# A graph-attention kernel whose last chunk of 25 slots is worked in steps of 16 and 9

## What was changed

The last chunk (t = 124) covers slots 0 to 15, and a further step (t = 125) covers slots 16 to 24 of the same loaded buffers. Each of the two has its own arithmetic, emptying and store. The last 9 gathers count on a semaphore of their own. Buffers of a short step are packed: `narrow` takes the first elements of the flat buffer. The loops of POOL, DVE and ACT leave their last two steps unrolled. All other chunks keep their shapes.

```diff
+CUT = 16
+    STEPS = T + 1
+        def slots_of(t):
+            if isinstance(t, int) and t >= T - 1:
+                return (0, CUT) if t == T - 1 else (CUT, CHUNK)
+            return 0, CHUNK
+        def narrow(ap, slots):
+            return flat(ap)[:, 0:H * slots].rearrange("p (h s) -> p h s", h=H)
             def store_running(t, b, before):
                 sp.wait_ge(dump_ready, t + 1)
-                sp.dma_start(running_v[:, bass.ds(t * (CHUNK * RW), CHUNK * RW)],
-                             dump[:, b, :, :].rearrange("p c w -> p (c w)")).then_inc(dumped[b], 16)
+                lo, hi = slots_of(t)
+                at = min(t, T - 1) * CHUNK if isinstance(t, int) else t * CHUNK
+                sp.dma_start(running_v[:, bass.ds((at + lo) * RW, (hi - lo) * RW)],
+                             dump[:, b, 0:hi - lo, :].rearrange("p c w -> p (c w)")).then_inc(dumped[b], 16)
             pairwise(sp, T, load_chunk, store_running, lag=2)
+            store_running(T, T % 2, T // 2)
-            sp.wait_ge(terms_ready, T)
+            sp.wait_ge(terms_ready, STEPS)
             def gather_chunk(t, b, before):
-                for c in range(CHUNK):
+                last = isinstance(t, int) and t == T - 1
+                for c in range(CUT if last else CHUNK):
                     gather(rows[:, b, c, :], table, src_c[:, b, c:c + 1]).then_inc(rows_in[b], 16)
+                for c in range(CUT if last else CHUNK, CHUNK):
+                    gather(rows[:, b, c, :], table, src_c[:, b, c:c + 1]).then_inc(end_in, 16)
-            pairwise(pool, T, gather_and_seed)
-            pool.wait_ge(dumped[0], 16 * ((T + 1) // 2))
-            pool.wait_ge(dumped[1], 16 * (T // 2))
+            pairwise(pool, T, gather_and_seed, after=2)
+            pool.wait_ge(dumped[0], 16 * ((STEPS + 1) // 2))
+            pool.wait_ge(dumped[1], 16 * (STEPS // 2))
-            pairwise(act, T, weights, empty)
+            pairwise(act, STEPS, weights, empty, after=2)
             def chunk(t, b, before):
+                lo, hi = slots_of(t)
+                n = hi - lo
+                slots = n + 1
                 at_least(dve, summed, t)
+                if n < CHUNK:
+                    dve.memset(keep_t[:, :, 0], 0.0)
+                    dve.memset(fade_t[:, :, 0], 0.0)
...
                 dve.wait_ge(added, t + 1)
-                dve.wait_ge(rows_in[b], 16 * CHUNK * (before + 1))
+                if part:
+                    dve.wait_ge(end_in, 16 * (CHUNK - CUT))
+                elif n < CHUNK:
+                    dve.wait_ge(rows_in[src_b], 16 * (CHUNK * came + CUT))
+                else:
+                    dve.wait_ge(rows_in[src_b], 16 * CHUNK * (came + 1))
...
-            pairwise(dve, T, chunk)
+            pairwise(dve, STEPS, chunk, after=2)
```

More of the change, by code:

```diff
@@ L209, in gnn_kernel @@
         run_seed_in, staged, seed_out, seeds_ready = sem("run_seed_in"), sem("staged"), pair("seed_out"), sem("seeds_ready")
-        src_in, dstc_in, seed_in, feat_in, rows_in = pair("src_in"), pair("dstc_in"), pair("seed_in"), pair("feat_in"), pair("rows_in")
+        src_in, dstc_in, seed_in, feat_in, rows_in, end_in = pair("src_in"), pair("dstc_in"), pair("seed_in"), pair("feat_in"), pair("rows_in"), sem("end_in")
         carries, scores_ready, kept, seeded, tgt_filled, added, scored, leaked, floored, topped = (
@@ L257, in gnn_kernel, with flat, flat4, narrow4 @@
         assert NG % 2 == 0
+        def slots_of(t):
+            if isinstance(t, int) and t >= T - 1:
+                return (0, CUT) if t == T - 1 else (CUT, CHUNK)
+            return 0, CHUNK
+        def flat(ap):
+            return ap.rearrange("p h s -> p (h s)")
+        def flat4(ap):
+            return ap.rearrange("p h w s -> p (h w s)")
+        def narrow(ap, slots):
+            return flat(ap)[:, 0:H * slots].rearrange("p (h s) -> p h s", h=H)
+        def narrow4(ap, slots):
+            return flat4(ap)[:, 0:H * HW * slots].rearrange("p (h w s) -> p h w s", h=H, w=HW)
         @block.sync
@@ L568, in exps @@
             def exps(t, b):
+                lo, hi = slots_of(t)
                 act.wait_ge(expo_ready, t + 1)
-                act.activation(expd[:, :, :], expo[:, 0, :, :], ACT.Exp)
-                act.activation(share, expo[:, 1, :, :], ACT.Exp).then_inc(exps_ready, 1)
+                act.activation(narrow(expd[:, :, :], hi - lo), narrow(expo[:, 0, :, :], hi - lo), ACT.Exp)
+                act.activation(narrow(share, hi - lo), narrow(expo[:, 1, :, :], hi - lo), ACT.Exp).then_inc(exps_ready, 1)
             def widen(t, b):
+                lo, hi = slots_of(t)
+                slots = hi - lo + 1
                 act.wait_ge(fade_ready, t + 1)
                 at_least(act, summed, t - 1)
-                act.activation(fade_w[:, b, :, :, :], fade[:, b, :, None, :].to_broadcast([P, H, HW, SLOTS]), ACT.Copy).then_inc(fade_wide, 1)
+                act.activation(narrow4(fade_w[:, b, :, :, :], slots), narrow(fade[:, b, :, :], slots)[:, :, None, :].to_broadcast([P, H, HW, slots]),
+                               ACT.Copy).then_inc(fade_wide, 1)
             def empty(t, b, before):
+                lo, hi = slots_of(t)
+                slots = hi - lo + 1
                 act.wait_ge(summed, t + 1)
                 at_least(act, dumped[b], 16 * before)
-                act.activation(dump[:, b, :, 0:W].rearrange("p c (h w) -> p h w c", h=H), sums[:, b, :, :, 1:SLOTS], ACT.Copy)
-                act.activation(dump[:, b, :, W:RW].rearrange("p c h -> p h c"), top[:, b, :, 1:SLOTS], ACT.Copy).then_inc(dump_ready, 1)
+                act.activation(dump[:, b, 0:hi - lo, 0:W].rearrange("p c (h w) -> p h w c", h=H), narrow4(sums[:, b, :, :, :], slots)[:, :, :, 1:slots], ACT.Copy)
+                act.activation(dump[:, b, 0:hi - lo, W:RW].rearrange("p c h -> p h c"), narrow(top[:, b, :, :], slots)[:, :, 1:slots], ACT.Copy).then_inc(dump_ready, 1)
             def weights(t, b, before):
@@ L761, in scan @@
                 return dve.tensor_tensor_scan(dst_ap, factors, plus, 0.0, ALU.mult, combine)
[L763 to L767, removed]
             def chunk(t, b, before):
-                at_least(dve, summed, t)
[L772 to L778, removed]
+                lo, hi = slots_of(t)
@@ new lines, in chunk @@
+                n = hi - lo
+                slots = n + 1
+                part = isinstance(t, int) and t == T
+                src_b = (T - 1) % 2 if part else b
+                came = (T - 1) // 2 if part else before
+                old = slots_of(t - 1)[1] - slots_of(t - 1)[0] if isinstance(t, int) and t else CHUNK
+                keep_t, seed_t, tgt_t = (narrow(ap[:, :, :], slots) for ap in (keep, seed_s, tgt_s))
+                tgt_old = narrow(tgt_s[:, :, :], old + 1)
+                att_t, expd_t, share_t = narrow(att[:, :, :], n), narrow(expd[:, :, :], n), narrow(share, n)
@@ new lines, in chunk @@
+                att_st, fade_t, terms_t = narrow(att_s[:, :, :], slots), narrow(fade[:, b, :, :], slots), narrow4(terms, slots)
+                expo_t = [narrow(expo[:, i, :, :], n) for i in range(2)]
+                top_t, top_old = narrow(top[:, b, :, :], slots), narrow(top[:, 1 - b, :, :], old + 1)
+                sums_t, sums_old = narrow4(sums[:, b, :, :, :], slots), narrow4(sums[:, 1 - b, :, :, :], old + 1)
+                at_least(dve, summed, t)
+                if n < CHUNK:
+                    dve.memset(keep_t[:, :, 0], 0.0)
+                    dve.memset(fade_t[:, :, 0], 0.0)
@@ new lines, in chunk @@
+                dve.wait_ge(dstc_in[src_b], 16 * (came + 1))
+                dve.tensor_tensor(keep_t[:, :, 1:slots], dst_c[:, src_b, None, lo + 1:hi + 1].to_broadcast([P, H, n]),
+                                  dst_c[:, src_b, None, lo:hi].to_broadcast([P, H, n]), ALU.is_equal).then_inc(kept, 1)
+                dve.wait_ge(seed_in[src_b], 16 * (came + 1))
+                dve.tensor_copy(seed_t[:, :, 0], tgt_old[:, :, old])
+                dve.tensor_copy(seed_t[:, :, 1:slots], seed_c[:, src_b, lo:hi, :].rearrange("p c h -> p h c")).then_inc(seeded, 1)
@@ L779, in chunk @@
                 dve.wait_ge(seeded, t + 1)
                 dve.wait_ge(kept, t + 1)
-                scan(flat(tgt_s[:, :, :]), flat(keep[:, :, :]), flat(seed_s[:, :, :]), ALU.add).then_inc(tgt_filled, 1)
+                scan(flat(tgt_t), flat(keep_t), flat(seed_t), ALU.add).then_inc(tgt_filled, 1)
                 dve.wait_ge(tgt_filled, t + 1)
-                dve.wait_ge(scores_ready, t + 1)
-                dve.tensor_tensor(att[:, :, :], banks[:, 7, SCORES:SCORES + CHUNK * H].rearrange("p (c h) -> p h c", h=H), tgt_s[:, :, 1:SLOTS], ALU.add).then_inc(added, 1)
+                dve.wait_ge(scores_ready, T if part else t + 1)
@@ L786, in chunk @@
+                dve.tensor_tensor(att_t, banks[:, 7, SCORES + lo * H:SCORES + hi * H].rearrange("p (c h) -> p h c", h=H), tgt_t[:, :, 1:slots], ALU.add).then_inc(added, 1)
```

(46 more changed lines are left out.)

## What the kernel has to compute

```python
h = relu(layernorm(x)) @ W_node.T                  # [nodes, 4, 32]
e = edge_attr_64 @ W_edge.T                        # [edges, 4, 32]
att = sum(concat([h[src], h[tgt], e]) * a, -1)     # [edges, 4]
att = where(att > 0, att, 0.2 * att)
m   = maximum(segment_max(att, tgt), 0.0)
ex  = exp(att - m[tgt])
denom = segment_sum(ex, tgt) + (num_edges - deg) * exp(-m)
out = x + segment_sum(ex / denom[tgt] * h[src], tgt)
```

## The kernel as it stood

| what | value |
|---|---|
| median of three runs | 4386.72 us |
| profiled execution, its own time / its span | 4391.52 us / 4389.7 us |
| POOL busy | 3265.0 us (74%) |
| DVE busy | 2339.2 us (53%) |
| ACT busy | 1344.4 us (31%) |
| gathers of source rows (L357) | 3125, 947 ns each, 961.5 us idle before them, of which 942.9 issue |
| preparation of the last chunk on DVE (L773 to L785) | 1.19 us, from 4201.23 to 4202.42 |
| last chunk's last gather issued / last store's landing seen by POOL | 4212.59 / 4245.11 |
| wait of POOL for that store | 31.6 us, once |

### One profiled run, no edit

How to read it: one execution, slowest core, us unless ns; L and a number is a source line. 1 busy time by engine, 2 the same in 40 slices (tenths; PEclk the granted TensorE clock), 3 DMA queues, 4 the chain that set the end, 5 groups by cost and what they waited for, 6 DMA issues and landing times.

```text
span 4389.7 us, 20876 instructions
## 1 busy us (share of the span) xinstructions
PE 799.2 (18%) x4044; PEld 777.9 (18%) x4044; DVE 2339.2 (53%) x2967; ACT 1344.4 (31%) x964; POOL 3265.0 (74%) x3434
## 2 busy tenths in 40 slices
PE   4301212121111111111111111212121212121200
PEld 4201211111111111111111111112121212121200
DVE  7205555555555555555555555656564656464643
ACT  5402232323232323232323232323232323232320
POOL 6677777777777777777777777777777777777757
PEclk7555555555555555555555555555555555555555
DMA  8703444444444444444444444444444444444435
GB/s 256 244 2 110 152 127 152 127 151 127 152 127 152 127 152 127 152 127 151 127 152 129 150 129 149 132 146 132 146 134 144 136 143 137 141 139 140 140 113 149
DMA packets 225741, 616.64 MB, mean 140 GB/s; under 512 B 117040, under 2 KB 129840, under 8 KB 209088
## 3 DMA queue, kind: packets, MB, share of 16 engines
q0 software_dynamic: 114240, 249.95, 23.6%
q1 hardware_dynamic: 98720, 359.93, 22.5%
q10 hardware_dynamic: 12768, 6.62, 0.7%
HBM read 378.66 MB, written 237.57 MB: 140 GB/s over the span
## 4 chain that ended last, share of the span: by engine, by line
POOL 64%; issue 25%; DMA 5%; ACT 3%; DVE 2%; POOLq 0%; SPq 0%; PE 0%; ACTq 0%; DVEq 0%
POOL rows L357 60%; ACT dump L582 2%; DMA src_c<-in_src 2%; POOL seeds L360 2%; POOL dump L357 2%; DMA rows<-table,src_c 1%; DMA dump<-in_dst,piece_i 1%; ACT signs L514 1%; DMA dump<-running,last_idx 1%; DVE past L619 0%; DMA table<-tab 0%; DVE sums L761 0%; SPq L327 0%; DMA running<-dump 0%; DVE top L761 0%
## 5 line engine op out<-in xcount | busy, mean ns | idle before, releaser
L357 POOL DMA_INDIRECT rows<-table,src_c x3125 | 2958.6, 947 | 961.5 <-issue 942.9
L493 PE MATMUL banks<-wscore,feat_c 128*128 128x8 f32 x3250 | 714.4, 362 | 3318.8 <-DVE banks L815 3285.4
L493 PEld LDWEIGHTS banks<-wscore,feat_c 128*128 128x128 f32 x3250 | 702.7, 331 | 3330.7 <-DVE banks L815 3131.6
L761 DVE TENSOR_TENSOR_SCAN sums<-fade_w,banks 128x3432 f32<-128x3432 f32 x125 | 912.9, 7303 | 4.3
L789 DVE TENSOR_TENSOR att<-att,rows 128x100 f32<-128x100 f32 x125 | 41.8, 334 | 1606.0 <-DMA rows<-table,src_c 1606.0
L570 ACT ACTIVATE expd<-expo 128x100 f32<-128x100 f32 x125 | 35.8, 286 | 2612.3 <-DVE expo L804 2612.3
L582 ACT ACTIVATE dump<-sums 128x3300 f32<-128x3300 f32 x125 | 773.2, 6186 | 4.6 <-DVE sums L761 4.6
L815 DVE TENSOR_TENSOR banks<-rows,banks 128x3300 f32<-128x3300 f32 x125 | 764.9, 6119 | 0.0
L576 ACT ACTIVATE fade_w<-fade 128x3432 f32<-128x3432 f32 x125 | 383.1, 3065 | 82.8 <-DVE fade L811 82.8
L357 POOL DMA_INDIRECT dump<-running,last_idx x98 | 97.3, 993 | 31.7 <-issue 28.4
L360 POOL DMA_INDIRECT seeds<-seed_val,seed_idx x98 | 94.9, 968 | 29.9 <-issue 29.9
(11 more groups left out here) (129 smaller groups left out, 719.1 us busy)
## 6 DMA issues: line engine op xcount, KB each, us to landing
running<-dump SPq DMA_DIRECT2D x125, 1700.0 KB, 6.5
feat_c<-in_feats SPq DMA_DIRECT2D x125, 832.0 KB, 8.1
rows<-table,src_c POOLq DMA_INDIRECT x3125, 2.6
rows<-in_x SPq DMA_DIRECT2D x21, 448.0 KB, 4.1
table<-tab ACTq DMA_DIRECT2D x14, 462.0 KB, 8.0
out<-fade_w SPq DMA_DIRECT2D x14, 448.0 KB, 4.8
seeds<-blank SPq DMA_DIRECT2D x5, 1250.0 KB, 8.0
seed_c<-seeds SPq DMA_DIRECT2D x125, 50.0 KB, 7.0
```

The costliest lines, as they stand in the source:

```text
L357: return pool.indirect_dma_start(to, None, rows_of, bass.IndirectOffsetOnAxis(ap=idx, axis=0))
L493: last = pe.matmul(banks[:, 7, SCORES + i * 2 * H:SCORES + (i + 1) * 2 * H], feat_c[:, b, i, :], wscore[:, :, :].rearrange("p a h -> p (a ...
L761: return dve.tensor_tensor_scan(dst_ap, factors, plus, 0.0, ALU.mult, combine)
```

## Expected

Pool engine gathers, one every 1.25 us, set the pace; only the last chunk's tail is exposed. Sums at 4224.9, emptying until 4227.5, store landing near 4232.8 instead of about 4245: gain 12.3, predicted 4374.4 us, range 4371.0 to 4379.0.

## Measured

New time over old: 0.9969, so close to no change.

The changed kernel took 4374.66 us (median of 9 runs, 4369.2 to 4380.95) against 4386.52 us for the kernel before beside it (9 runs, 4384.48 to 4390.4). The ratio is 0.9969 with a 95% interval of 0.996 to 0.9978, so the change makes the kernel 0.31% faster: 11.9 us by the medians, 13.6 us by the ratio (9.7 to 17.5 by its interval).

A forecast was written before the change was run, and what follows sets the result against it.

The forecast's parts named there:

- That only the end of the last chunk counts: Last chunk: only the stretch from last gather to last store's landing is on the path; gain 12.3 us, nothing changes behind.
- The step of 16 slots costs nothing behind the last gather: Last chunk, vector engine: this step begins at 4203.9 and ends at 4215.7, about when the last rows land.
- Durations scaled by slots: Last chunk, vector engine: multiply 6.12 becomes 3.9 us, scan 7.32 becomes 4.8 for 16 slots; 2.2 and 2.8 for 9.
- the preparation: Start of the step of 9 slots: 1.3 us, being 1.19 in the table plus two small memsets.
- small operations: Last chunk's arithmetic: 3.5 us for 25 slots before, taken as 3.1 for 16 and 2.9 for 9.
- ScalarE is the longer branch: Last chunk: ScalarE empties 16 slots until 4225.0 and 9 until 4227.5, against 4238.4 before; vector engine's sums stand at 4224.9.
- The last store takes about 5 us: End of last chunk: 6.4 us before; 16-slot store and x reloads share its queue; lands near 4232.8.
- The strongest way to slower, pauses between unrolled gathers: Last two chunks' gathers, outside the loop: 0.4 us pause on each of 50 loses 20 us, 4394 us; slower 0.03.

## Looking back

### Why the forecast held, and which of its terms was off

The forecast was 4374.4 us, a gain of 12.3 us; 4374.66 us was measured (ratio 0.9969, 0.996 to 0.9978). The main cause of the gain is that the arithmetic of the last chunk's first 16 slots runs while its last 9 rows are gathered. With that overlap alone taken away, by letting the first step wait for all 25 rows, the kernel was no longer measurably faster (ratio 0.9996, 0.9986 to 1.0006), and the stretch from the start of the last gather to the start of the fetch that waits for the last store took 30.0 us, against 18.9 with the change and 32.5 before. The overlap is 11.1 us of the 13.6 won in that stretch. The other 2.5 us are what emptying and storing in two steps saves (6.4 us), less what the arithmetic in two steps costs (3.9 us).

- **That only the end of the last chunk counts.** This held. POOL's wait for the last store fell from 31.6 to 18.0 us. The ratio of the runs gives 13.6 us too, but with an interval from 9.7 to 17.5. The forecast had nothing change behind that wait; there the changed kernel's trace was 2.0 us longer (146.6 against 144.6), and whether the change costs that is not shown.
- **The step of 16 slots costs nothing behind the last gather.** This nearly held. It started at 4200.63, with the 16th row landed, and ended at 4212.51, 3.4 us after the last gather started, where a chunk's rows land after 2.5; the forecast had 3.1 us. The following step never waited for rows.
- **Durations scaled by slots.** Multiply 3.97 and 2.31 us (forecast 3.9 and 2.2), scan 4.83 and 2.90 (4.8 and 2.8). The sums stood 12.3 us after the last gather started, exactly as forecast (4224.9 less 4212.6). To the tenth that is luck: the step of 16 ended 0.3 us late and multiply and scan of the 9 took 0.25 us more, while the preparation took 0.95 us instead of 1.3 and the small operations of the 9 slots 2.7 instead of 2.9. The small operations do not scale with slots: for the same product of `keep` and `top` 0.26, 0.23 and 0.20 us with 100, 64 and 36 elements, and the forecast took them so. The Trainium skill, VectorE: DVE Perf Modes, section on the TRN2 errata, gives `(N+151)/0.96` ns for an fp32 `tensor_tensor` add. An estimate by it for this product is 261, 224 and 195 ns; the trace agrees.
- **ScalarE is the longer branch.** The forecast had ScalarE still emptying the 16 slots when VectorE's last sums were ready, until 12.4 us after the start of the last gather. This did not hold, by a hair. The 16 slots were emptied at 4221.15, before the sums of the last 9 were complete at 4221.41, so the chain goes through VectorE. The end of all emptying, 14.7 us after the last gather started, was still close to the forecast's 14.9. One sum of the forecast leaves a term unsaid: exponentials at 4218.5 and a widening of 1.2 us do not make 4220.8; the missing 1.1 us is what the kernel before took from its exponentials (4217.16) to its widening (4218.22). With the last chunk cut into 20 and 5 slots ScalarE did become the longer branch: the emptying of 20 slots ended 2.1 us after the last sums, the stretch took 26.4 us, and the ratio was 0.9985 (0.9975 to 0.9995).
- **The last store takes about 5 us.** This was the mis-sized term. From the end of the emptying to POOL's fetch the forecast had 5.3 us and the trace 4.15: the 0.61 MB landed after 3.36 us. The 1.09 MB before it had been issued 2.7 us earlier and landed 1.3 us after the small store was issued. That this head start matters is shown: with both stores issued together the last one took 6.04 us and the stretch 22.1 us. What the reloads of x cost is not shown, as no run took them away; in the kernel before, the last 1.70 MB store with them right behind it took 6.4 us, and that of the chunk before, with nothing behind it, 5.5. The Trainium skill, DMA: Bandwidth & Descriptors, section Anatomy of one DMA, fits 2.0 us plus bytes over 436e3 per us for transfers of the pool engine's path. An estimate by it is 3.4 us for 0.61 MB and 5.9 us for 1.70 MB. These stores go through SyncE; the trace has 3.36 us, which agrees, and 6.4 us for the one store before, which is 0.5 more.
- **The strongest way to slower, pauses between unrolled gathers.** They did not come. With the loops of the kernel before unrolled at their end and no split the ratio was 0.9994 (0.9985 to 1.0004) and the stretch 32.65 us. The gaps between the last gathers stayed at 0.30 us.

So the stretch won 13.6 us where 12.3 were forecast; 1.15 of the 1.3 us between them is the last store. That the medians give 11.9, still nearer to the forecast, is not evidence for the size of the store: single executions of the changed kernel spread over almost 12 us.

### What to carry to other kernels

Where a serial tail follows the last arrival of data, cut the last tile so that the first part's work ends just as the last data land; the size follows from the arrival rate and the work per slot, not from making the last part as small as possible. With the cut at 16 of 25 slots the first part ended 3.4 us after the last gather started, about 1 us after its rows had landed. With the cut at 20 it ended 10.6 us after that start, and kept about half of what the cut at 16 brought (stretch 26.4 us against 18.9 and 32.5 before). No cut below 16 was run, so that 16 is the best is not shown. Check also the program order of the engine that drains: an emptying placed behind the next step's weights waits for them even if its input is ready. With the cut at 20 it started 3.8 us after the sums that it empties.

### What the runs showed of the hardware

- A small store right behind a large one in the same queue is not cheap: 0.34 MB behind 1.36 MB issued 1.2 us earlier took 4.95 us, 0.61 MB behind 1.09 MB issued 2.7 us earlier took 3.36 us, and the same 0.61 MB with both issued together 6.04 us. With the two stores close together, 1.70 MB in all took 6.2 and 6.4 us from the first issue to the last landing, and one store of 1.70 MB 6.4.
- In the two traces without the split the last store of 1.70 MB, with two loads of 0.45 MB issued right behind it, took 6.4 us, and the one before it, with nothing behind it, 5.5 us.
- The last gather of the rows started between 4209.12 and 4213.12 us in six traces, although every gap between gathers shown here was 0.30 us. The first of them started between 172.9 and 176.8 us, and single gathers vary: the sum of 3,125 came to 2955.4 us in one trace and 2960.4 in another. A gain of 12 us is read more sharply in the stretch that the change touches than in one execution's span.
